# Values ahead of stacked keys, the A slots first, layer norm 2 by two row scalings, gate products of 384 columns

### What does this kernel compute?

```python
h = one_hot(x) @ weight                       # 8 x 512 x 192
t = layernorm(h)
u = _ln(t, ln1_w, ln1_b)
k, v, sr = u @ Wk_a.T, u @ Wv_a.T, sigmoid(u @ Wr_a.T)
y = bi_wkv(decay / 512, first / 512, k, v)    # forward and backward scan over the tokens
t = t + sr * y @ Wo_a.T
u = _ln(t, ln2_w, ln2_b)
kf = square(relu(u @ Wk_f.T))                 # 768 hidden channels
t = t + sigmoid(u @ Wr_f.T) * (kf @ Wv_f.T)   # the gate: 192 channels
h = h + t
n = layernorm(h)
h = h + gelu(n @ in_weight.T + in_bias) @ out_weight
```

### Which lines change?

- Token mixer: `value_a` is multiplied before the stacked keys, and slot A goes first on every engine: its common maximum, weights, states, receptance and numerators stand ahead of those of S. `gain` of A is taken in halves. PSUM banks are dealt out anew.
- Layer norm 2: rows are centred and scaled by the weight, then scaled by the reciprocal deviation (VectorE the even tile, ScalarE the odd one), and turned by four plain transposes. The bias goes in as rounded part and remainder are split off. The products with the diagonal and the bias are gone.
- Gate: the rounded part of `Wr_f` and its remainder are adjacent, so that one matmul of 384 columns takes both. A tile has a bank of its own; ScalarE copies the remainder's half, VectorE adds the two, and the tanh follows after the half's hidden chunks.
- Order: GpSimd's remainder of `rf_w` no longer waits for `gain`; ScalarE rounds the second part of `in_w` after `split_high("mix0")`.

```diff
     SLOTS = ["F", "G", "S"]
     TOKENS = ["tiles01", "tile2", "tile3"]
     VARIANCES = TOKENS + LN
-    TAKEN = ["vA", "vB", "vB_rev", "rB", "rB_rev", "rA"]
+    TAKEN = ["vA", "rA", "vB", "vB_rev", "rB", "rB_rev"]
     MAXIMA = ["F_first", "F", "G", "S"]
     DISTANCES = ["F", "G", "S"]
     FACTORS = ["F_in", "F_keep", "G_in", "G_keep", "S_in", "S_keep"]
     VALUES = ["F", "G", "S"]
-    STATES = ["F_den", "G_den", "S_den", "F_num", "G_num", "S_num"]
-    WEIGHTS = ["F", "G", "A_centre", "S_centre", "S"]
+    STATES = ["F_den", "F_num", "G_den", "S_den", "G_num", "S_num"]
+    WEIGHTS = ["A_centre", "F", "G", "S_centre", "S"]
     ARGUMENTS = ["F", "S"]
-    POOL_PRODUCTS = ["F_den", "G_den", "A_centre", "F_num", "S_centre", "G_num0"]
+    POOL_PRODUCTS = ["A_centre", "F_den", "F_num", "G_den", "S_centre", "G_num0"]
     DVE_PRODUCTS = ["S_den", "S_num", "G_num1"]
     DENS = ["A", "B"]
-    NUMS = ["B", "A0", "A1"]
+    GAINS = ["A0", "B", "A1"]
+    NUMS = ["A0", "B", "A1"]
+    GATED = ["B", "A0", "A1"]
     OUTS = ["attn0", "attn1", "attn2", "attn3", "chan0", "chan1", "chan2", "chan3"]
...
             weigh_values(0)
             backward_argument()
+            weigh_values(1)
+            weigh_centre(centre_a, "A_centre", vA, slice(None))
             weigh_state(0, st_den, "F_den")
-            weigh_values(1)
+            weigh_state(0, st_num, "F_num")
             weigh_state(1, st_den, "G_den")
             weigh_values(2)
-            weigh_centre(centre_a, "A_centre", vA, slice(None))
-            weigh_state(0, st_num, "F_num")
             weigh_centre(centre_s, "S_centre", vS, half(0))
             weigh_state(1, st_num, "G_num", half(0))
...
 
-            def odd_diagonal(h):
-
-                e = LN.index(f"mix{h}")
+            def normalise_odd(h):
+
+                e, j = LN.index(f"mix{h}"), 2 * h + 1
+                act.wait_ge(scaled_ready, h + 1)
                 act.wait_ge(rstd_ready, nth(VARIANCES, f"mix{h}"))
-                a.activation(diag[:, 2 * h + 1, :], ident[:, 0:P], ACT.Identity, scale=ln_rstd[:, e, 1:2])\
-                    .then_inc(odd_diag_ready, 1)
+                a.activation(normed[:, j, :], normed[:, j, :], ACT.Identity, scale=ln_rstd[:, e, 1:2])\
+                    .then_inc(odd_normed_ready, 1)
 
             def split_high(event):
 
-                c, (bank_a, bank_b) = half(int(event[-1])), ln_banks(event)
+                c, up, (bank_a, bank_b) = half(int(event[-1])), slice(64, 128), ln_banks(event)
                 act.wait_ge(t_filled, nth(LN, event))
-                a.activation(act_a[:, 0, c], bank_a[:, c], ACT.Identity).then_inc(high_ready, 1)
-                a.activation(act_b[64:128, c], bank_b[64:128, c], ACT.Identity).then_inc(high_ready, 1)
+                bias_a, bias_b = ((vecs[:, LN2_B:LN2_B + 1], vecs[up, LN2_B + 1:LN2_B + 2]) if event[:3] == "mix"
+                                  else (0.0, 0.0))
+                a.activation(act_a[:, 0, c], bank_a[:, c], ACT.Identity, bias=bias_a).then_inc(high_ready, 1)
+                a.activation(act_b[up, c], bank_b[up, c], ACT.Identity, bias=bias_b).then_inc(high_ready, 1)
 
...
-                if s == 1:
+                if s == 0:
                     act.wait_ge(value_filled, 1)
                     take(vA[:], value_a)
-                if s == 2:
-                    weights("F")
+                if s == 1:
+                    weights("A_centre")
                 act.wait_ge(act_step, new_done)
...
 
+            def gate_parts(h):
+
+                for j in (2 * h, 2 * h + 1):
+                    event = f"gate{j}"
+                    act.wait_ge(ring_filled, nth(RING_ORDER, event))
+                    a.activation(gate_part[:, j, :], ring_bank(event)[:, C:2 * C], ACT.Identity)\
+                        .then_inc(gate_part_ready, 1)
+
+            def open_gate(h):
+
+                act.wait_ge(gate_sum_ready, 2 * h + 2)
+                g = gate[:, 2 * h:2 * h + 2, :].rearrange("p j c -> p (j c)")
+                a.activation(g, g, ACT.Tanh, scale=0.5).then_inc(gate_ready, 1)
+
...
             decay_factors(0)
             decay_factors(1)
+            weights("F")
+            weights("G")
+            act.wait_ge(rec_filled, 1)
+            take(rA[:], rec_a, func=ACT.Tanh, scale=0.5)
             decay_factors(2)
-            weights("G")
-            weights("A_centre")
+            weights("S_centre")
             act.wait_ge(value_rec_filled, 1)
             take(vS[low, :], value_rec_b[low])
             take(vS[up, :], value_rec_b[low, ::-1])
-            weights("S_centre")
             weights("S")
             take(rB[low, :], value_rec_b[up, half(0)], func=ACT.Tanh, scale=0.5)
             take(rB[up, :], value_rec_b[up, half_rev(0)], func=ACT.Tanh, scale=0.5)
-            act.wait_ge(rec_filled, 1)
-            take(rA[:], rec_a, func=ACT.Tanh, scale=0.5)
             a.preload_act_table_set("natural_log_exp_and_others")
             invert("A")
...
-            a.activation(zB_rev[:], zB[:, ::-1], ACT.Identity).then_inc(zb_rev_ready, 1)
+            a.preload_act_table_set("gelu_and_others")
+            normalise_odd(0)
+            split_high("mix0")
             high_part(in_w, raw_in, in_high, 1)
-            a.preload_act_table_set("gelu_and_others")
-            odd_diagonal(0)
-            split_high("mix0")
-            for m in range(3):
+            for m in range(2):
                 take_ring(f"kf0.{m}")
-            odd_diagonal(1)
-            for m in range(3, 5):
+            normalise_odd(1)
+            for m in range(2, 4):
                 take_ring(f"kf0.{m}")
             split_high("mix1")
-            take_ring("kf0.5")
-            take_ring("gate0")
+            for m in range(4, NH):
+                take_ring(f"kf0.{m}")
+            gate_parts(0)
             for m in range(NH):
                 take_ring(f"kf1.{m}")
-            take_ring("gate1")
+            open_gate(0)
+            gate_parts(1)
+            open_gate(1)
...
 
-            def centre_scale(h):
+            def scale_rows(h):
 
                 dve.wait_ge(ln2_in, 16)
                 for j in (2 * h, 2 * h + 1):
                     src = resid[:, j, :] if h else attention_bank(j)
-                    ins = v.scalar_tensor_tensor(normed[:, j, :], src, mean_var[:, 1, j, 0:1], ln2[:, 0, :],
+                    ins = v.scalar_tensor_tensor(normed[:, j, :], src, mean_var[:, 1, j, 0:1], ln2_w[:],
                                                  ALU.subtract, ALU.mult)
-                ins.then_inc(normed_ready, 1)
-
-            def even_diagonal(h):
-
-                e = LN.index(f"mix{h}")
+                ins.then_inc(scaled_ready, 1)
+
+            def normalise_even(h):
+
+                e, j = LN.index(f"mix{h}"), 2 * h
+                dve.wait_ge(scaled_ready, h + 1)
                 dve.wait_ge(rstd_ready, nth(VARIANCES, f"mix{h}"))
-                v.tensor_scalar(diag[:, 2 * h, :], ident[:, 0:P], ln_rstd[:, e, 0:1], None, ALU.mult)\
+                v.tensor_scalar(normed[:, j, :], normed[:, j, :], ln_rstd[:, e, 0:1], None, ALU.mult)\
+                    .then_inc(normed_ready, 1)
...
-                    v.scalar_tensor_tensor(dst, bank[r, c], 1.0, high.bitcast(F32), ALU.mult, ALU.subtract)\
+                    bias = vecs[r, LN2_B + part:LN2_B + part + 1] if event[:3] == "mix" else 0.0
+                    v.scalar_tensor_tensor(dst, bank[r, c], bias, high.bitcast(F32), ALU.add, ALU.subtract)\
                         .then_inc(low_ready, 1)
...
 
             def gain(name):
 
-                dve.wait_ge(taken_ready, nth(TAKEN, "rA" if name == "A" else "rB_rev"))
-                dve.wait_ge(inv_ready, nth(DENS, name))
-                dst, rec = (gain_a, rA) if name == "A" else (gain_b, rB)
-                v.scalar_tensor_tensor(dst[:], rec[:], 1.0, den_bank[name], ALU.add, ALU.mult).then_inc(gain_ready, 1)
+                dve.wait_ge(taken_ready, nth(TAKEN, "rB_rev" if name == "B" else "rA"))
+                dve.wait_ge(inv_ready, nth(DENS, name[0]))
+                if name == "B":
+                    dst, rec, inv = gain_b[:], rB[:], den_bank["B"]
+                else:
+                    c = half(int(name[1]))
+                    dst, rec, inv = gain_a[:, c], rA[:, c], den_bank["A"][:, c]
+                v.scalar_tensor_tensor(dst, rec, 1.0, inv, ALU.add, ALU.mult).then_inc(gain_ready, 1)
 
             def gate_values(name):
 
                 dst, src = (zB[:], gain_b[:]) if name == "B" else (zA[:, half(int(name[1]))],
                                                                    gain_a[:, half(int(name[1]))])
-                dve.wait_ge(gain_ready, nth(DENS, name[0]))
+                dve.wait_ge(gain_ready, nth(GAINS, name))
                 dve.wait_ge(num_filled, nth(NUMS, name))
...
+            def gate_sum(j):
+
+                bank = ring_bank(f"gate{j}")
+                dve.wait_ge(gate_part_ready, j + 1)
```

(173 more changed lines are left out.)

11 lines of the change are left out of this document (5 added, 6 removed).

### Where does the old version spend its time?

How to read it: one execution, slowest core, us unless ns; L and a number is a source line. 1 busy time by engine, 2 the same in 40 slices (tenths; PEclk the granted TensorE clock), 3 DMA queues, 4 the chain that set the end, 5 groups by cost and what they waited for, 6 DMA issues and landing times.

```text
span 78.5 us, 1126 instructions; the slowest of 8 cores (77.5 to 78.5 us)
## 1 busy us (share of the span) xinstructions
PE 69.2 (88%) x380; PEld 56.0 (71%) x380; DVE 49.4 (63%) x123; ACT 40.1 (51%) x81; POOL 35.1 (45%) x39
## 2 busy tenths in 40 slices
PE   0299959999992969999999999999999999999970
PEld 0287634444430328889979999999979989999960
DVE  3622686799999979947859459985638734101110
ACT  6001028739999999999235456600212773580000
POOL 1087962088099999850306899940200120000000
DMA  0671139999981000000000000000000000100111
GB/s 1 67 271 25 25 38 279 161 301 288 317 305 68 0 4 0 0 4 8 0 0 0 0 0 0 8 0 0 0 0 0 0 0 0 57 2 0 50 50 50
DMA packets 2581, 4.67 MB, mean 59 GB/s; under 512 B 641, under 2 KB 1606, under 8 KB 2576
## 3 DMA queue, kind: packets, MB, share of 16 engines
q1 hardware_dynamic: 2384, 4.50, 20.7%
q0 software_dynamic: 192, 0.10, 0.7%
HBM read 4.50 MB, written 0.39 MB: 62 GB/s over the span
## 4 chain that ended last, share of the span: by engine, by line
PE 55%; ACT 15%; DMA 13%; issue 5%; POOL 4%; DVE 3%; SPq 0%; POOLq 0%; DVEq 0%
PE ps L1034 17%; DMA raw_kf<-in_w_kf 8%; PE ps L935 6%; PE ps L926 3%; PE ps L929 3%; PE ps L931 3%; PE ps L927 3%; PE ps L932 3%; DMA h<-in_table,rows 3%; POOL h L310 3%; PE ps L1001 3%; ACT new_in L386 2%; DMA ids<-in_ids 2%; ACT new_in L394 2%; ACT ps L387 2%
## 5 line engine op out<-in xcount | busy, mean ns | idle before, releaser
L959 PE MATMUL ps<-still 128*128 128x512 f32 x26 | 8.4, 470 | 3.4 <-DVE still L759 3.4
L265 POOL TENSOR_TENSOR ln_rstd<-ln_arg,minus_half 128x2 f32<-128x2 f32 x4 | 2.8, 702 | 16.5 <-DVE ln_arg L543 16.5
L959 PEld LDWEIGHTS ps<-still 128*128 128x128 f32 x26 | 5.7, 228 | 4.5 <-DVE still L759 3.4
L1034 PE MATMUL ps<-vf_w,hid 128*128 128x192 f32 x48 | 8.3, 326 | 0.0
L1034 PE MATMUL ps<-out_w,hid 128*128 128x192 f32 x48 | 8.1, 326 | 0.0
L439 ACT ACTIVATE hid<-ps,vecs 128x256 f32<-128x256 f32 x12 | 5.7, 474 | 4.7 <-PE ps L932 3.5
L1034 PEld LDWEIGHTS ps<-out_w,hid 128*128 128x128 f32 x48 | 7.8, 190 | 0.0
L1034 PEld LDWEIGHTS ps<-vf_w,hid 128*128 128x128 f32 x48 | 7.7, 190 | 0.0
L752 DVE TENSOR_TENSOR resid<-ps,resid 128x192 f32<-128x192 f32 x4 | 1.4, 357 | 9.0 <-PE ps L1034 9.0
L310 POOL DMA_INDIRECT h<-in_table,rows x4 | 4.2, 1056 | 3.9 <-issue 3.9
L437 ACT ACTIVATE hid<-ps 128x256 f32<-128x256 f32 x12 | 4.4, 385 | 2.7 <-PE ps L1001 1.3
(11 more groups left out here) (182 smaller groups left out, 201.6 us busy)
## 6 DMA issues: line engine op xcount, KB each, us to landing
raw_kf<-in_w_kf SPq DMA_DIRECT2D x2, 384.0 KB, 4.7
raw_in<-in_w_in SPq DMA_DIRECT2D x1, 768.0 KB, 9.4
vf_w<-in_w_vf SPq DMA_DIRECT2D x1, 576.0 KB, 10.4
out_w<-in_w_out SPq DMA_DIRECT2D x1, 576.0 KB, 11.3
qkv_w<-in_w_qkv SPq DMA_DIRECT2D x1, 416.0 KB, 4.3
out<-resid SPq DMA_DIRECT2D x4, 96.0 KB, 1.6
wo_w<-in_w_wo SPq DMA_DIRECT2D x1, 288.0 KB, 7.1
raw_rf<-in_w_rf SPq DMA_DIRECT2D x1, 192.0 KB, 6.6
```

What stands on the lines that cost most here:

```text
L265: g.tensor_tensor(ln_rstd[:, e, :], ln_arg[:, e, :], minus_half[:, 0, :], ALU.pow).then_inc(rstd_ready, 1)
L959: mm(bank, still[:, 0:P], still[:], start=True, stop=True)
L1034: ins = mm(o, hid[:, m, j * P:(j + 1) * P], w[:, m, :], start=(m == 0), stop=(m == NH - 1))
```

### How fast was the old version?

| | before |
|---|---|
| time, median of 3 runs | 80.5 us (80.09 to 80.55) |
| the profiled execution's own time | 80.58 us |
| its span on the slowest core (all cores) | 78.5 us (77.5 to 78.5) |
| PE busy | 69.2 us, 88% |
| DVE busy | 49.4 us, 63% |
| ACT busy | 40.1 us, 51% |
| POOL busy | 35.1 us, 45% |
| PE busy in 17.00 to 29.20 us | 10.16 of 12.20 us |
| ACT busy in 17.00 to 29.20 us | 12.05 of 12.20 us |
| PE busy in 29.20 to 40.50 us | 11.22 of 11.30 us |
| PE busy in 40.50 to 50.60 us | 10.08 of 10.10 us |

### Faster or slower?

Faster: a run takes 1.3% less time than it did.

| | before | after |
|---|---|---|
| time, median of 10 runs | 80.54 us | 79.45 us (79.13 to 79.94) |
| ratio to before, 95% interval | | 0.9874 (0.9844 to 0.9904) |
| profiled execution: span of the slowest core (all cores) | 78.5 us (77.5 to 78.5) | 77.6 us (76.7 to 77.6) |
| DVE busy | 49.4 us | 51.6 us |
| POOL busy | 35.1 us | 35.0 us |

The kernel became 1.3% faster, 1.1 us, where 2.1 us had been forecast and 78.4 us stood as the likeliest time; 79.45 us lies inside the range. The granted clock is 1.000 on all eight cores, so the rival with the halved clock did not occur. One of the ten runs before was slow (84.74 us); the ratios leave such runs out and are taken against runs of the kernel before made beside the run in question, so they are not the quotients of the medians printed here.

What follows compares the result with a forecast made beforehand. ScalarE was taken to bound the work to about 29.8 us, then TensorE, nearly always busy from 40 us, except VectorE's chain behind the second channel product. Savings of 2.9 us less 0.8 us left 2.1 us: 78.4 us, range 77.2 to 80.0 us.

Steps and rivals of the forecast that it cites:

- the rival with the halved clock: Token mixer: TensorE idles 29 to 34 us, clock halves, 4.7 us after 40.5 us doubles: 83 us; slower by over 1%: 0.08.
- 2.9 us won ahead of the channel product: Sum of forecast savings in token mixer, layer norm 2 and gate, before part is given back: 2.9 us.
- 0.8 us given back at VectorE: Second channel product: gate sums precede VectorE's squares, so its gating waits for VectorE rather than TensorE; 0.8 us taken off.
- The token mixer, 1.0 us forecast: Token mixer's end: A sums already done, B's numerator no longer queues behind them; gating of B starts about 1.0 us earlier.
- Layer norm 2 and gate, 1.9 us forecast: Layer norm 2 saves 0.4 us in the first half, 1.3 us in the second; the gate 0.2 us less.
- The gate's 0.2 us: Gate on TensorE: six matmuls in place of ten, where a half costs 1.1 us; estimated 0.2 us less.

### Why was the prediction right in direction and twice too large?

The change puts the large slots of the token mixer first, turns layer norm 2 into two row scalings and plain transposes, and computes the gate in wider matmuls. I forecast 2.9 us won ahead of the channel product, 0.8 us given back at VectorE, and a time of 78.4 us; it was 79.45 us against 80.54 us.

**The main cause.** 2.2 us were won (0.65 us up to the gating of B, 1.58 us from there to the channel product), and 1.23 us were given back between the channel product and the gating of its second tile on VectorE (the second gating), because VectorE's squares of the hidden chunks take turns with GpSimd's instructions, one for one, and the change had made GpSimd's queue late. (The gating of B is VectorE's product of gain and numerator for the 64 stacked channels; times are medians over the cores from one event to the next.) It moved ScalarE's relu of the fifth chunk behind the split of layer norm 2's second half; GpSimd's third square waited 1.39 us for it, and everything in GpSimd's queue behind it moved too. With that one relu put back ahead of the split the kernel took 78.34 us, 0.9691 of before against 0.9874, and the stretch from the gating of B to the second gating shrank from 19.83 to 18.58 us, by 1.25 us, 1.04 us of it between the channel product and the second gating. With GpSimd's remainders of the last weights left out (zeros in their place, TensorE's work the same) it took 78.12 us, and the same left out of the kernel before changed nothing (0.9983): there TensorE was the later of the two. With the old gate put back alone, and so without its two sums on VectorE, the stretch was 19.38 us: the squares started one of GpSimd's instructions earlier. With the old gate and the relu put back together it was 18.67 us, so the sums cost only where the queue is late.

**The step that failed.** It was the deduction: the squares "start only about 1 us earlier; so the gating of the second channel product, now at 54.74 us, will wait for VectorE rather than TensorE", at 0.8 us. That VectorE would be the one waited for was right; the size was 1.23 us. I put the relu's new place at nothing, and I carried the squares' 5.61 us over as if they were a duration, with an earlier start giving an earlier end. Counted from the first relu of the scans, on the slowest core of each kernel, they started 1.3 us earlier (27.64 against 28.98 us) and ended 0.1 us later (34.72 against 34.59 us); counted from the gating of B, on every core, they started 0.5 us earlier and ended 1.0 us later. They are not work of 5.6 us: with the remainders left out of the kernel before each took about 0.42 us, and beside a remainder one took 2.06 us. I had the row of the group, with its mean of 998 ns, and did not ask why a square took that long, nor follow GpSimd's queue back to what starts it.

The page SBUF — State Buffer of the Trainium skill, section "Who interferes with whom", says that the port pair shared by VectorE and GpSimd is "an exclusive lock", and that a VectorE instruction with both inputs in SBUF contends with a GpSimd instruction that reads SBUF. The trace agrees: squares of 0.42 us stretch to 2.06 us beside GpSimd. The section also says that a VectorE instruction with at most one SBUF input does not contend, outside the modes that use both ports. The trace agrees here too: the gate's sums, which read one input from PSUM, take 0.62 us for two while GpSimd ends a square and adds the residual.

**The token mixer, 1.0 us forecast.** The gating of B came 0.65 us earlier; the term was too large. On the slowest cores its wait for TensorE did not vanish but fell from 1.07 to 0.51 us, and on four of the eight cores it was only 0.33 to 0.35 us before: there VectorE itself came later, with a product that took 1.00 us in place of 0.53 us in front, and the gating of B was only 0.1 us later than on the others. No run undid the token mixer's part alone, so what holds the rest of the 1.0 us stays open.

**Layer norm 2 and gate, 1.9 us forecast.** 1.58 us were measured from the gating of B to the channel product. Layer norm 2 alone in the kernel before gave 1.07 us of it, with 0.49 us of waiting for VectorE left in front of its transposes. With the relu put back the 1.58 us become 1.79 us, near the forecast. The gate's 0.2 us were right as a price (0.18 us with the relu put back) and not received in the change, since TensorE waited 0.2 us for a ring bank that the late relu held.

**The net.** With the queue in order the same parts give 2.4 us between the first relu and the second gating (36.89 to 34.51 us), and 78.34 us. That is the time forecast, but by luck: 2.6 us won and 0.2 us given back, not 2.9 and 0.8, and 0.14 us of the 2.6 us is only that more cores had the shorter first stage. For the change itself the forecast of 2.1 us came from a sum 0.7 us too high and a deduction 0.4 us too small.

**The rival.** TensorE was to idle in the token mixer and fall to the lower clock, with 4.7 us of work taking twice as long. It did not idle: it was busy 4.80 of 4.80 us from 29.20 to 34.00 us, and the granted clock stayed at 1.00. No row shows the 4.7 us, so this rival's price stays untested.

### What carries over to other kernels?

When a group's mean is well above what one instruction of its size takes, its total is not a duration: find what it takes turns with, and predict its end from the other engine's queue and from how many of that queue's instructions are left when it starts. Before moving an instruction in an in-order queue, list who waits for it and what stands behind that waiter; here one relu of 0.4 us, moved behind 1 us of splits, held a queue of 7.3 us on GpSimd. When an engine gets ahead, the next one with slack sets the time: a part that had cost nothing before can then take back half of the gain, here 1.23 of 2.23 us.

### What did the runs show of the hardware that was not expected?

The taking of turns is strict. Beside a row of GpSimd instructions five VectorE squares started one by one, each 0.25 us behind its neighbour there. The same six squares took 6.09, 7.08 and 7.42 us in three of the kernels, by where GpSimd stood when they began: without the gate's sums they started 0.9 us earlier than in the change and ended only 0.6 us earlier.

From the gating of B to the second gating one kernel's time repeats to 0.02 us over the eight cores (19.82 to 19.84 us after), while spans differ by 0.9 us; so this stretch tells apart what the total time could not.
